# One DVE operation in place of two for an edge's row, and a chunk's DVE work over two units

### What does this kernel compute?

```python
h = relu(layernorm(x))
past, future = src, dst
fwd = relu(relu(concat(h[future], h[past], edge_attr) @ W1f + b1f) @ W2f + b2f)
bwd = relu(relu(concat(h[past], h[future], edge_attr) @ W1b + b1b) @ W2b + b2b)
fwd_agg = segment_sum(fwd, future, 12500)
bwd_agg = segment_sum(bwd, past, 12500)
x = x + mlp(concat(fwd_agg, bwd_agg))
```

### What was edited?

DVE's `place` ends in one operation in place of two: ACT copies 127 minus the count, with Relu, so a negative room becomes 0; DVE takes the sum over an edge's own cell times minus the row stride and adds the spot, which now holds 127 strides more. `owners` for the next chunk moves from the unit of `place` to the unit behind it, unless the next chunk's slot is that unit. `turn`, its copy and the storing of the rows move from `index_at` to two units later for all spans but the first; DVE's `indices` stays. The loads of the next span's first three source rows are then issued together in the third unit from the end (`u = 22`), where one unit each from `u = 20` on issued one.

```diff
--- before.py
+++ after.py
@@ -368,6 +368,8 @@
                         step(nc.vector.tensor_single_scalar(src_i[:, :], src_i[:, :], UNIT.bit_length() - 1, ALU.arith_shift_right))
                         step(nc.vector.tensor_copy(away[:, :], src_i[:, :]))
                         step(nc.vector.scalar_tensor_tensor(out=spot[:, :], in0=away[:, :], scalar=float(1 - SLOTS), in1=spot[:, :], op0=ALU.mult, op1=ALU.add))
+                        step(nc.vector.tensor_scalar(span_at[:, :], span_at[:, :], float((P - 1) * SLOTS), None, ALU.add))
+                        step(nc.vector.tensor_scalar(spot[:, 0:HEAD], spot[:, 0:HEAD], float((P - 1) * SLOTS), None, ALU.add))
                         ahead = spot[:, HEAD:NT].rearrange("p (s t) -> p s t", t=SPAN_TILES)
                         step(nc.vector.tensor_tensor(ahead, ahead, span_at[:, 1:SPANS].unsqueeze(2).to_broadcast(by_span), ALU.add))
                         in_chunks = bins[:, :, 0].rearrange("p (n t) -> p n t", t=CHUNK)
@@ -408,8 +410,8 @@
             taken = [sb(f"taken{r}", [P, BLOCKS], BF16, c=c) for r in range(2)]
             held_now = sb("held_now", [P, BLOCKS], BF16, c=c)
             ranked = sb("ranked", [P, CHUNK, BLOCKS], BF16, c=c)
-            rank = sb("rank", [P, CHUNK], c=c)
-            slot = sb("slot", [P, CHUNK], c=c)
+            free = sb("free", [P, CHUNK], c=c)
+            room = sb("room", [P, 1], c=c)
             src_at = [sb(f"src_at{k}", [P, SLOTS, 2], BF16, c=c) for k in range(2)]
             info = [sb(f"info{k}", [P, 2 * SLOTS], c=c) for k in range(2)]
             row_t = sb("row_t", [SLOTS, P], BF16, c=c)
@@ -498,6 +500,10 @@
                 def index_at(self):
                     return UNITS - 4 if self.first else UNITS - 8
 
+                @property
+                def turn_at(self):
+                    return self.index_at if self.first else self.index_at + 2
+
                 def at(self, m):
                     return m if self.first else first_chunk(self.j) + m
 
@@ -533,7 +539,7 @@
 
                 def owners_at(self, u):
                     now = self.order()
-                    return [(z, m) for (earlier, _, _), (_, z, m) in zip(now, now[1:]) if earlier == u]
+                    return [(z, m) for (earlier, _, _), (at, z, m) in zip(now, now[1:]) if (earlier if at == earlier + 1 else earlier + 1) == u]
 
                 def loads_at(self, u):
                     now = self.order()
@@ -647,15 +653,17 @@
                             if u == z.load_at:
                                 all_sent(after)
                                 load_rec(after)
-                            if u == z.index_at + 1:
+                            if u == z.turn_at + 1:
                                 keep_rows(after)
                             if z.first and u == UNITS - 2:
                                 rows_kept(after)
                                 for n in range(ROW_BUFFERS):
                                     load_src(after, n)
-                            elif not z.first and u >= UNITS - ROW_BUFFERS:
-                                if u == UNITS - ROW_BUFFERS:
+                            elif not z.first and u >= UNITS - 3:
+                                if u == UNITS - 3:
                                     rows_kept(after)
+                                    for n in range(ROW_BUFFERS - 3):
+                                        load_src(after, n)
                                 load_src(after, u - (UNITS - ROW_BUFFERS))
 
                     zero_span, one_span = Span(0), Span(1)
@@ -736,13 +744,12 @@
                         reach(dve, a_taken, n + 1)
                         nc.vector.tensor_tensor(ranked[:, :, :], taken[q][:, :].unsqueeze(1).to_broadcast([P, CHUNK, BLOCKS]),
                                                 own[q][:, :, :], ALU.mult).then_inc(v_rank, 1)
-                        reach(dve, v_rank, n * 3 + 1)
-                        nc.vector.tensor_reduce(rank[:, :], ranked[:, :, :], AX, ALU.add).then_inc(v_rank, 1)
-                        reach(dve, v_rank, n * 3 + 2)
-                        nc.vector.tensor_scalar(slot[:, :], rank[:, :], float(P - 1), float(SLOTS), ALU.min, ALU.mult).then_inc(v_rank, 1)
-                        reach(dve, v_rank, n * 3 + 3)
+                        reach(dve, v_rank, n * 2 + 1)
+                        nc.vector.tensor_reduce(free[:, :], ranked[:, :, :], AX, ALU.add).then_inc(v_rank, 1)
+                        reach(dve, v_rank, n * 2 + 2)
                         at = spot[:, first:first + CHUNK] if z.known else spot[:, bass.ds(first, CHUNK)]
-                        nc.vector.tensor_tensor(to_row[z.k][:, m, :], slot[:, :], at, ALU.add).then_inc(v_to_row, 1)
+                        nc.vector.scalar_tensor_tensor(out=to_row[z.k][:, m, :], in0=free[:, :], scalar=float(-SLOTS), in1=at,
+                                                       op0=ALU.mult, op1=ALU.add).then_inc(v_to_row, 1)
 
                     def keep_fullest(z):
                         reach(dve, a_held, z.s + 1)
@@ -865,10 +872,11 @@
                             for which, m in z.owners_at(u):
                                 owners(which, m)
 
+                    nc.vector.memset(room[:, :], float(P - 1)).then_inc(v_init, 1)
                     nc.vector.memset(total[:, :], 0.0).then_inc(v_init, 1)
                     for q in range(2):
                         nc.vector.memset(parts[q][:, :, :], 0.0).then_inc(v_init, 1)
-                    dve.wait_ge(v_init, 3)
+                    dve.wait_ge(v_init, 4)
                     for q in range(2):
                         nc.vector.memset(parts[q][:, :, WINDOW + ALL:WINDOW + BWD], 1.0).then_inc(v_init, 1)
                     zero_span = Span(0)
@@ -911,9 +919,9 @@
 
                     def copy_taken(z, m):
                         n = z.n(m)
-                        reach(act, v_rank, n * 3 - 5)
+                        reach(act, v_rank, n * 2 - 3)
                         reach(act, s_behind, n + 1)
-                        nc.scalar.activation(taken[z.ring(m, 2)][:, :], p_rank[:, 0:BLOCKS], ACT.Copy).then_inc(a_taken, 1)
+                        nc.scalar.activation(taken[z.ring(m, 2)][:, :], p_rank[:, 0:BLOCKS], ACT.Relu, bias=room[:, 0:1], scale=-1.0).then_inc(a_taken, 1)
 
                     def copy_held(z):
                         reach(act, v_full, z.s)
@@ -982,7 +990,7 @@
                             for which, m in z.chunks_at(u):
                                 if m < which.chunks:
                                     copy_near(which, m)
-                            if not z.last and u == z.index_at:
+                            if not z.last and u == z.turn_at:
                                 copy_turned(after)
                             if u == 1 and not z.first:
                                 copy_node(z.before())
@@ -998,6 +1006,7 @@
                             if after.next().there and u == 2:
                                 fill(after.next())
 
+                    act.wait_ge(v_init, 1)
                     zero_span = Span(0)
                     for m in range(TAIL):
                         copy_taken(zero_span, m)
@@ -1154,7 +1163,7 @@
                             if u >= 1 or not z.first:
                                 add_up(*ago(z, u - 1))
 
-                    pe.wait_ge(v_init, 5)
+                    pe.wait_ge(v_init, 6)
                     zero_span = Span(0)
                     for m in range(TAIL):
                         count(zero_span, m)
```

### What does the profiler show before the change?

The page is one execution under the profiler, slowest core; times in us unless marked ns, Lnnn a source line. Parts: engine busy times, 40 slices in busy tenths (PEclk is TensorE's granted clock), DMA queues, the critical chain, the costliest instruction groups (busy, mean ns, idle before and its releaser), DMA issues. The chain is left out here.

```text
span 10070.8 us, 292595 instructions
## 1 busy us (share of the span) xinstructions
PE 8515.4 (85%) x92591; PEld 7079.1 (70%) x92591; DVE 6896.9 (68%) x17283; ACT 4452.2 (44%) x10911; POOL 3180.3 (32%) x3133
## 2 busy tenths in 40 slices
PE   1999999999999999999999995577777599698797
PEld 0777777777777777777777773466666599697697
DVE  6888888888888888888888883799999400201100
ACT  0666666666666666666666672122222000000000
POOL 1655555555555555555555540000000000000000
PEclk9999999999999999999999996799999899898799
DMA  5666666666665666566656651233333488685586
GB/s 146 168 167 167 167 164 173 166 164 164 166 166 162 175 164 169 162 167 168 171 164 165 169 137 41 88 115 113 113 114 110 155 295 272 220 295 185 174 295 235
DMA packets 1216587, 1704.02 MB, mean 169 GB/s; under 512 B 397357, under 2 KB 931869, under 8 KB 1212702
## 3 DMA queue, kind: packets, MB, share of 16 engines
q1 hardware_dynamic: 959896, 1472.75, 49.6%
q10 hardware_dynamic: 155458, 135.01, 5.2%
q0 software_dynamic: 100000, 81.80, 2.7%
HBM read 1272.19 MB, written 416.81 MB: 168 GB/s over the span
## 5 line engine op out<-in xcount | busy, mean ns | idle before, releaser
L696 POOL DMA_INDIRECT records<-raw,to_row x3125 | 3179.4, 1017 | 2742.2 <-DVE to_row L745 1885.8
L944 ACT ACTIVATE counted<-p_count 128x512 fp8e4<-128x512 f32 x2401 | 1371.1, 616 | 248.3 <-PE p_count L1110 244.0
L1110 PE MATMUL p_count<-parts,from_hot 128*128 128x256 bf16 x4802 | 1343.7, 280 | 141.3 <-DVE parts L814 131.4
L1092 PE MATMUL p_flow<-w,hidden 128*128 128x64 f32 x9604 | 1379.9, 288 | 69.8 <-ACT hidden L897 17.4
L1092 PEld LDWEIGHTS p_flow<-w,hidden 128*128 128x128 f32 x9604 | 1209.0, 197 | 251.7 <-ACT hidden L897 150.2
L1115 PE MATMUL p_fwd<-parts 128*96 128x272 bf16 x4802 | 1368.3, 286 | 0.0
L1083 PE MATMUL p_hidden<-tall,w_stack 80*128 80x512 f32 (+1 forms) x2450 | 1284.5, 606 | 30.7 <-issue 30.7
L824 DVE TENSOR_TENSOR total<-p_bwd,total 128x388 f32<-128x388 f32 x1225 | 673.4, 550 | 681.7 <-PE p_fwd L1115 644.5
L1114 PE MATMUL p_bwd<-parts,from_hot 128*128 128x113 bf16 x4802 | 1048.9, 218 | 0.1
L1076 PEld LDWEIGHTS p_tall<-identity,rec 128*80 128x80 f32 x4802 | 558.3, 120 | 693.3 <-issue 686.0
L897 ACT ACTIVATE hidden<-p_hidden,b 128x512 f32<-128x512 f32 x1225 | 831.2, 679 | 421.7 <-PE p_hidden L1083 420.1
(11 more groups left out here) (222 smaller groups left out, 14870.5 us busy)
## 6 DMA issues: line engine op xcount, KB each, us to landing
dst_row<-in_dst SPq DMA_DIRECT2D x625, 320.0 KB
l_piece<-counts SPq DMA_DIRECT2D x343, 476.0 KB
l3a_piece<-counts SPq DMA_DIRECT2D x343, 476.0 KB, 4.4
l3b_piece<-counts SPq DMA_DIRECT2D x343, 476.0 KB, 4.4
counts<-counted SPq DMA_DIRECT2D x1176, 136.0 KB
l_src_row<-src_rows SPq DMA_DIRECT2D x343, 448.0 KB, 3.9
src_row<-src_rows SPq DMA_DIRECT2D x1176, 128.0 KB
rec<-records SPq DMA_DIRECT2D x49, 2550.0 KB
```

Source lines behind the costliest of these rows:

```text
L696: nc.gpsimd.indirect_dma_start(out=records[z.k], out_offset=bass.IndirectOffsetOnAxis(ap=to_row[z.k][:, m, t:t + 1], axis=0), in_=raw[r][: ...
L944: nc.scalar.activation(counted[r][:, 2 * n:2 * n + 2, 0:MAIN], p_count[n][:, :].rearrange("p (b w) -> p b w", b=2), ACT.Copy, saturate=Tru ...
L1092: last = nc.tensor.matmul(p_flow[:, i * 2 * D:(i + 1) * 2 * D], hidden[q][:, i * P:(i + 1) * P], w2[:, :], start=False, stop=i == cells_in ...
L1110: counting = nc.tensor.matmul(p_count[i // 2][:, (i % 2) * MAIN:(i % 2 + 1) * MAIN], from_hot[q][:, i, :], parts[q][:, i, 0:MAIN], start=T ...
```

### How long did it take before?

| what | before |
|---|---|
| median of 3 runs | 10066.76 us (10056.87 to 10070.54) |
| the profiled execution: its own time | 10072.63 us |
| its span in the trace | 10070.8 us |
| PE busy | 8515.4 us (85%) |
| DVE busy | 6896.9 us (68%) |
| ACT busy | 4452.2 us (44%) |
| POOL busy | 3180.3 us (32%) |
| 1500 to 2000 us, inside the loop: PE, DVE, ACT busy | 462.53, 427.27, 333.83 us |
| granted PE clock in that stretch | 0.96 |
| 5900 to 10070 us, behind the loop: PE, DVE busy | 3249.22, 1909.74 us |
| DVE's idle time before `add_bwd` (L824), waiting for PE's `p_fwd` | 644.5 us in 609 waits |

### Did it help?

Run time went down by 4.9%.

The changed kernel takes 9566.12 us (median of 4 runs, 9557.7 to 9574.75) where the kernel before takes 10065.64 us in the same comparison: 499.5 us less, a ratio of 0.9505 with a 95% interval of 0.9488 to 0.9521. The forecast was 9803 us, in a range from 9735 to 9905 us; the gain is 1.9 times the forecast.

A forecast was written before the change was run, and what follows sets the result against it. PE was taken to set the pace of the first layer's loop, held up by DVE; gains of 149, 110 and 15 us make 274 us, less 10 us for loads, giving 9803 us, range 9735 to 9905 us.

The forecast's parts named there:

- The pace: First layer's loop: PE sets the pace, busy 462.53 of 500 us, but waits for DVE at three places, about 311 us.
- The wait for the split messages: Unit behind a chunk: third piece up to 0.96 us earlier; 110 of 131 us, 15 of 30 for source rows.
- The turn: Once per span: turning two units after DVE makes the indices removes PE's 3.1 us wait, 149 us in all.
- The saved operation: Unit behind a chunk: one DVE operation less, 0.17 us, part of the third piece's up to 0.96 us.
- The loads at a span's end: Span ends: 10 us given back from the gain for the new schedule of loads.
- the strongest way to the other side: 48 span ends: late source-row transfers stall DVE, then PE, 6 us each, 288 us, ending at about 10,081 us.

### Why was the prediction wrong?

The direction and the places were right, the size was not: 264 us were forecast and 499.5 us came. The main cause of the measured 499.5 us is that DVE's order of work held PE up in nine of a span's 25 units, in its unit 1 and once per span at the turn, and that these waits cost more than the idle time listed beside them. With `owners` alone moved to the unit behind, the kernel took 9766.06 us in place of 10070.43 us, 304 us less; with the turn alone two units later it took 9859.85 us, 211 us less; with both, and without the saved operation, 9576.54 us against 10069.73 us, 493 us less, which is the changed kernel within the noise.

The step that failed is the same in two terms of the sum: each wait was priced by its idle time. The term for DVE's pieces and source rows was 125 us, and the units concerned took 242 us less in the changed kernel. The term for the turn was 149 us, and the two units around it took 272 us less.

**The pace.** "PE sets the pace of the loop, and DVE holds it up at three waits of 311 us together": right. The waits fell by 289 us, and the changed loop has PE busy for 5241 of 5380 us.

**The wait for the split messages, mis-sized.** The prediction took 110 us of 131 us, and 15 of the 30 us for the source rows, by the idle time beside the rows. The moved owners alone gave 304 us. The mechanism held (DVE's first operation of such a unit now waits for PE, 0.23 us in the unit looked at), but the term was too small. The profile's idle time before a matmul begins at the modelled end of the matmul before it, and matmuls overlap: in the units looked at, the first sum started 0.80 us behind the start of the look-up and in the changed kernel 0.31 us behind it, so 0.49 us were lost where the row said 0.34 us. The median unit of this kind fell from 4.61 to 4.15 us. With the owners alone moved, the nine units of this kind in each of 48 spans took 193 us less and unit 1 of each span 44 us less; another 63 us came at the turn, where PE's wait for the indices also got shorter (172.2 to 131.8 us). The Trainium skill's page "Perfetto Trace Analysis", section "Summary: the profiler window per engine type", states that the profiler reports an estimated end for a TensorE instruction. The trace agrees as far as it can: the look-up's reported end lies 0.15 us behind the start of the sums that follow it without a wait.

**The turn, mis-sized.** The prediction gave it 149 us, its idle time. With the turn alone moved, the unit that had held it and the next took 254 us less. Within 3 us behind each of the 48 turns the granted clock fell to 0.50, the 1.2 GHz level; in the span looked at, after 3.05 us of idle time, the unit with the turn took 9.33 us and the next 5.22 us, in place of 4.6 and 4.5 us. With PE kept busy by useless fp32 matmuls until the turn, which came no earlier, the clock was low behind 2 of the 48 turns, those two units took 124 us less, and the kernel took 9983.93 us against 10069.73 us: 86 us that the idle time doesn't show. By these two runs, about 124 of the 254 us were the slow clock and 130 us the delay itself. The time fell by only 211 us, as 27 us went into the units 19 and 21: with the stall gone DVE no longer catches up there, and the waits for the split messages grew from 131.4 to 169.0 us. The Trainium skill, page "TensorE: Matmul & The Clock Gate", section "What's actually happening", says that the array's default is the throttled clock and that activity releases it; the traces agree, 0.50 behind the idle time and 1.00 with the wait filled.

**The saved operation.** The prediction counted its 0.17 us as part of the 0.96 us by which the piece comes earlier, more than was needed. Right: alone it is worth 107 us (9963.39 us against 10070.43 us), of which 84 us in the nine units behind a chunk, or 0.20 us each, and on top of the later turn and the moved owners nothing clear of the noise (9576.54 us without it, 9566.12 us with it). ScalarE's copy became longer, 0.33 us in place of 0.24 us, and DVE's waits for it came to 0.3 us in a stretch of 500 us.

**The loads at a span's end.** 10 us were set aside for them, and the strongest way to the other side was a stall of 6 us per span there. It did not come: PE's wait for the source rows fell to 8.7 us in all, 6.2 us of it once. What did get worse lies close by: at the 10 returns of the loop PE waits for nothing that the profile shows, 39.2 us in place of 30.7 us, and the first and last units of the 48 spans take 441 us in place of 430 us. No run tells whether the loads have a part in that.

### What carries over to other kernels?

Price a wait of TensorE by the starts of its matmuls in units with the wait and units without it, not by the idle time, and look at the granted clock of the stretch behind it: here the idle time gave 264 us of 499.5 us. Where two edits shorten the same wait, their gains alone don't add: the three parts alone gave 304, 211 and 107 us, 622 us together, and the kernel with all three 499.5 us. An engine with 644.5 us of idle time can still hold up the one that sets the pace, if its work comes in the wrong unit.

### What was not expected of the hardware?

Adding 24 bf16 matmuls to the turn, in the eight places where the turn stands in the program, made an untouched loop of the next layer slower: PE got 43 waits of 135.1 us in all that the profile puts down to "issue", and the stage behind the first loop took 4068 us in place of 3961 us. The 8 fp32 matmuls, which execute as 16 matmul instructions with as many weight loads, left it at 3962 us. With its weight loads, the first edit adds 8 times 48, or 384, instructions for PE, the second 8 times 32, or 256. That it is the place of the instructions that counts was not tested by itself.

The Trainium skill, page "Runtime: NRT & Kernel Launch", section "Instruction fetch mechanics", states that instructions are fetched in blocks of 256 and that a taken branch to a block which isn't at hand stalls the engine. An estimate by that rule: the second edit moves what follows by a whole block and the first by one and a half. Both traces fit it, but two edits that also differ in number and kind of instruction don't prove it. An edit's effect is to be read from its own stage as well as from the total: here a gain of 105 us in one loop and a loss of 107 us behind it made a time that looked like "no change".
